# Attention block on one core: the fourth unit's scores moved ahead of the next tiles' projections

## The edit

For k > 0, TensorE computes scores(k, 3) right after scores(k, 2) (and the expert products, where there are any), ahead of the projections of the next pair; for k = 1 the key projection goes between the two. Key, value and query projections then form one run of 72 products. VectorE adds the mask of unit 3 and takes its maxima right after those of unit 2, and its row sums stand between the rotations of keys and of the first queries. GpSimd shifts unit 3 right after unit 2, and normalises it ahead of the low part of the keys. ScalarE takes both exponentials before it copies the values. The body for k = 0 keeps its order.

```diff
@@ GpSimd, body(k), k > 0
                     shift(k, 2)
+                    shift(k, 3)
                     x1_low(k - 1, 1)
                     normalise(k, 2)
                     rope_sum(n, 0)
-                    shift(k, 3)
+                    normalise(k, 3)
                     k_low(n)
                     k_blocks_low(n, 0, 0)
                     rope_sum(n, 1)
-                    normalise(k, 3)
                     q_low(n, 1)
                     rope_sum(n, 2)
                     k_blocks_low(n, 0, 1)
@@ ScalarE, body(k), k > 0
                     exps(k, 2)
+                    exps(k, 3)
                     value_high(n)
                     k_high(n)
                     k_blocks_high(n, 0)
-                    exps(k, 3)
                     k_blocks_high(n, 1)
                     q_high(n, 1)
@@ VectorE, body(k)
                 add_mask(k, 2)
                 row_max(k, 2)
+                if k > 0:
+                    add_mask(k, 3)
+                    row_max(k, 3)
                 if pair(k - 2):
                     finish(k - 2, 1)
                 o_low(k, 0)
@@
                 row_inverses(k, 2)
                 if k > 0:
                     rope(n, 0)
-                    add_mask(k, 3)
-                    row_max(k, 3)
+                    row_sums(k, 3)
+                    row_inverses(k, 3)
                     rope(n, 1)
-                row_sums(k, 3)
-                row_inverses(k, 3)
+                if k == 0:
+                    row_sums(k, 3)
+                    row_inverses(k, 3)
                 rope(n, 2)
@@ TensorE
-            def project_kv(n):
+            def project_keys(n):
                 pe.wait_ge(sm["hT_l"], 2 * n + 2)
                 if n > 1:
                     pe.wait_ge(sm["x1_sum"], 2 * (n - 2) + 1)
                 elif n == 1:
                     pe.wait_ge(sm["rope_terms"], 9)
                 project(n, b_q[0][:, 0:2 * P], D)
+
+            def project_values(n):
                 project(n, b_q[0][:, 2 * P:4 * P], D + P).then_inc(sm["kv_done"], 1)
+
+            def project_kv(n):
+                project_keys(n)
+                project_values(n)
@@ TensorE, body(k)
                 scores(k, 2)
                 if pair(k - 2):
                     add_experts(k - 2, 1)
+                if k == 1:
+                    project_keys(n)
+                if k > 0:
+                    scores(k, 3)
                 if k == 0:
                     project_q_part(n, 2, 0)
                     scores(k, 3)
@@
                 else:
-                    project_kv(n)
-                    scores(k, 3)
+                    if k > 1:
+                        project_keys(n)
+                    project_values(n)
                     project_q(n, 1)
                     project_q(n, 2)
                     output_layers(p, 0, 0)
```

## The program it belongs to

```python
h = einsum('bct,bcd->bdt', x, weights[condition])      # per sequence
q, k, v = h @ Wq.T, h @ Wk.T, h @ Wv.T                 # 32, 8, 8 heads of 16
scores = rope(q) @ rope(k).T / sqrt(16) + causal_mask
x = x + (softmax(scores) @ v) @ Wo.T
base = x @ W.T + 2 * sum over top-2 experts of gate * (x @ A.T) @ B.T
out = x + base @ (Wf + sum_e coeff_e * scale_e * Bf_e @ Af_e).T + bias
```

## Baseline

| what | before |
|---|---|
| median time, us | 295.87 |
| the profiled execution's own time, us | 299.32 |
| span of the profiled execution, us | 297.3 |
| TensorE products busy (share of the span) | 286.7 us (96%) |
| TensorE weight loads | 270.1 us (91%) |
| VectorE | 203.8 us (69%) |
| GpSimd | 185.2 us (62%) |
| ScalarE | 132.8 us (45%) |
| granted TensorE clock, mean | 0.994 |

### Its profile

How to read it: one execution, slowest core, us unless ns; L and a number is a source line. 1 busy time by engine, 2 the same in 40 slices (tenths; PEclk the granted TensorE clock), 3 DMA queues, 4 the chain that set the end, 5 groups by cost and what they waited for, 6 DMA issues and landing times.

```text
span 297.3 us, 6359 instructions
## 1 busy us (share of the span) xinstructions
PE 286.7 (96%) x2266; PEld 270.1 (91%) x2266; DVE 203.8 (69%) x489; ACT 132.8 (45%) x289; POOL 185.2 (62%) x176
## 2 busy tenths in 40 slices
PE   5999799999999999999999999999999999999995
PEld 4489699888998999999999999999999998998994
DVE  1289787856785669675867488667957585748554
ACT  1388263755283246433562437333643465234221
POOL 4068679957695838674894569484867388475010
PEclk9999889999999999999999999999999999999999
DMA  7970442033202150123202230215012200203011
GB/s 220 386 271 1 161 116 51 1 64 94 62 2 33 40 154 30 26 47 109 76 20 53 93 91 2 33 40 177 9 26 47 73 36 21 53 2 106 35 37 71
DMA packets 34433, 22.06 MB, mean 74 GB/s; under 512 B 21602, under 2 KB 28386, under 8 KB 34274
## 3 DMA queue, kind: packets, MB, share of 16 engines
q1 hardware_dynamic: 32146, 17.68, 21.0%
q10 hardware_dynamic: 2128, 3.96, 4.0%
q0 software_dynamic: 128, 0.02, 0.0%
HBM read 16.40 MB, written 5.24 MB: 73 GB/s over the span
## 4 chain that ended last, share of the span: by engine, by line
PE 76%; POOL 10%; DVE 7%; ACT 2%; issue 2%; DMA 2%; DVEq 0%; SPq 0%; POOLq 0%
PE b_qkv L1069 29%; PE b_out L1069 17%; PE b_s L1069 9%; PE b_po L1179 4%; PE b_mix L1082 4%; POOL q_sum L344 3%; POOL QT_lo L323 3%; PE b_s L1164 2%; PE b_po L1164 2%; PE b_out L1245 2%; PE b_out L1253 2%; POOL wqkv_raw L328 2%; POOL Kbd_lo L363 2%; DMA cw<-cs_dram 2%; PE b_out L1243 1%
## 5 line engine op out<-in xcount | busy, mean ns | idle before, releaser
L328 POOL TENSOR_TENSOR wqkv_raw<-wqkv_raw,rowmax 128x512 f32<-128x512 f32 x32 | 33.6, 1051 | 62.7 <-DVE rowmax L760 62.7
L1069 PE MATMUL b_qkv<-hT_hi,wqkv_hi 128*128 128x256 f32 x192 | 53.9, 281 | 0.0
L1069 PE MATMUL b_qkv<-hT_lo,wqkv_hi 128*128 128x256 f32 x192 | 53.6, 279 | 0.0
L1069 PE MATMUL b_qkv<-hT_hi,wqkv_lo 128*128 128x256 f32 x192 | 53.6, 279 | 0.0
L546 ACT ACTIVATE wqkv_raw<-wqkv_raw 128x512 f32<-128x512 f32 x32 | 20.2, 630 | 58.6 <-POOL wqkv_raw L328 58.6
L333 POOL TENSOR_TENSOR wqkv_raw<-wqkv_raw,rowinv 128x512 f32<-128x512 f32 x32 | 34.1, 1068 | 5.2 <-DVE rowinv L768 5.1
L1069 PEld LDWEIGHTS b_qkv<-hT_hi,wqkv_hi 128*128 128x128 f32 x192 | 36.1, 188 | 0.6 <-DVE hT_lo L713 0.5
L1069 PEld LDWEIGHTS b_qkv<-hT_hi,wqkv_lo 128*128 128x128 f32 x192 | 36.6, 190 | 0.0
L1069 PEld LDWEIGHTS b_qkv<-hT_lo,wqkv_hi 128*128 128x128 f32 x192 | 36.1, 188 | 0.0
L363 POOL TENSOR_TENSOR Kbd_lo<-kT_lo,const 128x512 fp32r<-128x512 f32 x32 | 33.6, 1059 | 0.6
L754 DVE TENSOR_TENSOR wqkv_raw<-b_s,const 128x512 f32<-128x512 f32 x32 | 22.1, 692 | 16.0 <-PE b_s L1069 15.6
(11 more groups left out here) (195 smaller groups left out, 782.3 us busy)
## 6 DMA issues: line engine op xcount, KB each, us to landing
xt<-x_dram SPq DMA_DIRECT2D x16, 256.0 KB, 3.7
wfull<-xT_dram SPq DMA_DIRECT2D x8, 512.0 KB, 3.5
out_dram<-afbf_sb SPq DMA_DIRECT2D x16, 256.0 KB, 2.1
wqkv_raw<-wqkv_dram ACTq DMA_DIRECT2D x3, 512.0 KB, 6.2
w2b_raw<-w2b_dram SPq DMA_DIRECT2D x2, 640.0 KB, 7.1
afbf_sb<-afbf_dram ACTq DMA_DIRECT2D x2, 512.0 KB, 5.1
wfull<-wf_dram SPq DMA_DIRECT2D x1, 1024.0 KB, 5.4
w2b_raw<-wo_dram ACTq DMA_DIRECT2D x1, 1024.0 KB, 5.8
```

Source lines behind the costliest of these rows:

```text
L328: nc.gpsimd.tensor_tensor(att[:, u % 2], att[:, u % 2], m, ALU.subtract).then_inc(sm["shifted"], 1)
L1069: last = nc.tensor.matmul(dst, a, b, start=(first and c == 0 and n == 0), stop=(final and c == len(chunks) - 1 and n == 2))
```

## Expected

The prediction took TensorE as the bound, busy 96% of the span. It summed 5 x 0.08 + 4 x 0.15 + 2 x 0.4 = 1.8 us onto 295.87, about 297.3, lowered to 296.9 us for overlapping holes; range 294.6 to 299.0 us.

## On the chip

Slower: a run takes 1.4% more time than it did.

The changed kernel took 300.84 us (median; 300.42 to 302.63), beside 296.44 us before: a ratio of 1.0142, 95% interval [1.0096, 1.0188], so 4.2 us slower, with 2.8 to 5.6 us in the interval. The prediction had 296.9 us and 299.0 us as its upper end.

A forecast was written before the change was run, and what follows sets the result against it.

The forecast's parts named there:

- GpSimd's chain: Six changed bodies: chain ends 0.3 to 0.4 us later, opening holes of 0.1 to 0.2 us in four, 0.4 in two.
- the slack ahead of the next scores: From GpSimd's last low query part (155.95 us) to the next scores (156.41 us): under half a microsecond to spare.
- The mask wait: Fourth scores wait for the mask add: a hole under 0.1 us in five bodies, covered by key projection in the first.
- The first body: Unit 3's mask and maximum push VectorE's key rotation back about 1 us; no cost to TensorE was given for this.
- holes that swallow one another: Terms summed to 1.8 us, about 297.3 us; some holes were taken to overlap, so the forecast became 296.9 us.
- The rival of the prediction: Unit 3's softmax before GpSimd's query work ends that chain earlier: half of 2.7 us returns, 294.5 us; no separate chance given.

## Looking back

### Why the prediction was too low

The change cost 4.2 us by the times, and 3.40 us by the trace in the stretch from the third scores of the first changed body to the next pair's scores at the end of the last. The main cause is GpSimd's order: with unit 3's normalising moved ahead, GpSimd stands 0.73 us waiting for ScalarE in the middle body, and its last low query part, for which the next scores wait, ends about 0.5 us later in each of the four middle bodies. Putting this one instruction back gave 2.12 us, and the kernel took 1.0047 [1.0009, 1.0086] of the time before in place of 1.0142. Two smaller causes are the fourth scores' wait for the mask add (a PSUM bank of their own for these scores gave 1.45 us back) and the order of the first changed body (0.99 us, of which some 0.5 is GpSimd's normalising again). With all three closed the kernel took 0.9964 [0.9918, 1.0010] of the time before. The prediction forecast slower and named the first two, but it came to +1.0 us, with 299.0 us as its end.

1. **GpSimd's chain: right in kind, and the slack ahead of the next scores was misread. This is the larger of the steps that failed.** The prediction said that unit 3's normalising had filled the time in which GpSimd waits for ScalarE's high query part, and that about 0.5 us of wait would show; it was 0.73 us. It then set a lateness of 0.3 to 0.4 us against a slack of under half a microsecond, and priced what was left at 0.1 to 0.2 us in each of four bodies and 0.4 us in two, 1.4 us in all. The lateness was 0.50 to 0.52 us in the four. The slack was all but absent. It had been taken from 155.95 us, the end of GpSimd's last low part, to 156.41 us, where the chain starts the next scores; but 156.41 us is the drawn end of the expert product ahead, and the first product of the next scores started at 156.25 us, 0.30 us after the low part. In the changed kernel, where these scores wait for that low part, they still start 0.25 or 0.26 us after its end. So some 0.05 us could be lost without a price (0.04 to 0.10 in the four bodies), and the delay showed nearly whole: the four bodies grew by 0.40 to 0.48 us where 0.15 was allowed, and the other two by 0.91 and 0.59 us where 0.4 was.

2. **The mask wait: read as covered, and it was not.** The prediction set the end of the mask add (139.60 us) beside the end of the expert products (139.66 us) and allowed under 0.1 us in each of five bodies, 0.4 us in all. With another PSUM bank for these scores, and so no wait, 1.45 us came back, 0.29 us a body. Again a drawn end was the wrong mark. Where nothing is waited for, the next product starts 0.17 us after the start of a 328-column one, long before the drawn end 0.34 us after that start, and its weights are loaded 0.15 us ahead of it; from these figures I estimate that the mask would have to be there some 0.3 us before that drawn end. The Trainium skill says in TensorE: Matmul & The Clock Gate, Step-by-step: what each phase is for, that TensorE pulls weight loads ahead of products in flight; the traces agree (the load starts 0.15 us before its product where nothing is waited for), and show that the wait takes this lead away (0.01 us). It also says in Perfetto Trace Analysis, Matmuls, that independent groups should rotate through different PSUM banks so that the emptying of one overlaps the next; the run with another bank agrees, with 1.45 us. That in the first of the six bodies the key projection covers this wait was right: with the other bank that body stayed at 19.17 us (19.14 without).

3. **The first body: seen, and not followed to its end.** The prediction noted that the key rotation on VectorE comes about 1 us later, but gave its effect on TensorE no price. The second query projection writes where the keys lay, so it waits for that rotation. In the first changed body it waited 0.75 us, and that body took 19.14 us for 18.23. The rotation was late because ScalarE took unit 3's exponential ahead of the copy of the values, for which VectorE stood idle 0.67 us before it could begin:

```profile
77.98 0.63 ACT L546 ACTIVATE wqkv_raw<-wqkv_raw 128x512 f32<-128x512 f32 x1 [1.45 <-POOL wqkv_raw L328]
78.51 0.35 ACT L506 COPY vT<-b_qkv 128x256 f32<-128x256 f32 x1
78.96 0.42 DVE L745 TENSOR_TENSOR rope_cos<-b_qkv,const 128x256 f32<-128x256 f32 x1 [0.67 <-ACT vT L506]
80.34 0.38 PE L1073 MATMUL b_qkv<-hT_hi,wqkv_hi 128*128 128x256 f32 x1 [0.75 <-DVE rope_sin L748]
```

   Read in the changed kernel's timelines of ScalarE, VectorE and TensorE: the exponential ends at 78.61 us, the copy is done after it, then comes the rotation, then the projection, 1.02 us after the start of the product before it. But this wait is not the whole of the body's loss. With GpSimd's normalising alone put back, TensorE still waited here, for 0.89 us, and the body took 18.64 us:

```profile
81.55 0.39 PE L1073 MATMUL b_qkv<-hT_hi,wqkv_hi 128*128 128x256 f32 x1 [0.89 <-DVE rope_sin L748]
```

   So of the 0.91 us by which this body grew, 0.50 is GpSimd's normalising. The 0.41 us that are left go to the late rotation, by the chain of that kernel, which runs from the exponential through copy, rotation and this projection to the next scores; no run takes the rotation's lateness away by itself. With all of this body in its old order it took 18.23 us again.

4. **The sum, and holes that swallow one another: wrong in the main.** The terms give 1.8 us, and 295.87 + 1.8 is 297.7 us, not the 297.3 that stands there; so 0.8 us and not 0.4 was taken off on the way to 296.9 us. In the bodies 2 to 6 nothing was swallowed. GpSimd's work on unit 3 starts from the mask add that follows the fourth scores, so a gap ahead of these scores delays that chain too, and the two losses come one after the other: closing the mask wait left the time from the last expert products to the next scores at 1.27 us (1.31 us before), and in the three bodies where the kernels can be compared at the same pace of the projections, both together gave back what each gave alone to within 0.04 us. Only in the first body did two losses share time, as said.

5. **The run of 72 products brings nothing that the traces show.** In the middle body the keys', values' and queries' products took 2.73 + 5.66 = 8.39 us in two runs before and 8.16 us in one run of 72 after. That is not the joining: the two runs went at different paces (see the end), and a run of 72 at the slower pace took 8.48 us. In the changed kernel the pace did not show in the time either: its body with 8.48 us took 18.82 us, like those with 8.17, since GpSimd set their length. With all gaps closed the stretch took 177.79 us for 178.21 before; a gain of that size is not shown by the times.

The rival of the prediction, that unit 3's earlier softmax would let GpSimd end sooner, did not come true in the changed kernel: GpSimd's last low part came 0.50 us or more later in every body. With all three gaps closed it came 0.21 to 0.23 us sooner than in the kernel before in three of the six bodies (17.77 us after the first product of the third scores for 17.98 in the last). So there may be something in it once no wait is opened; no run separates it from the pace of the projections.

### What to carry to other kernels

On an engine that does nothing but follow a chain, an instruction that stands between two halves of a round trip to another engine is worth its place: before moving it, ask what the engine will wait for in the slot it leaves. Read slack from the first product in the timeline and not from a merged chain, whose pieces can begin at a drawn end, and take off what passes between the release and the start (0.25 us from GpSimd's drawn end here). A wait counts as covered on TensorE only if its release comes before the next product could start, a start-to-start step after the last one, and its weights before that; the last product's drawn end is too late a mark. Price a moved operation on every later reader in each special body (first, last), not only in the steady one. And when edits are tested one by one, look where in the kernel each gives its time back before adding them up.

### What the runs showed of the hardware that was not expected

Two paces of the same products. At a granted clock of 1.00 (2.4 GHz) the 128x256 projections followed each other on average either every 113.5 ns or every 117.8 ns, and one pace held through a whole run of them: 72 products took 8.16 to 8.18 us or 8.48 us, and in the kernel before the 48 query products took 5.65 or 5.66 us in five bodies and 5.44 us in the first. Of the five runs of 72 in a kernel, one was slow in the changed kernel and one with the first body in the old order, none with the bank of their own, and three each with the normalising put back and with all three edits. The Trainium skill gives 262 cycles for 256 columns as an isolated gap, an estimated 109 ns at full clock (TensorE: Matmul & The Clock Gate, Back-to-back issue gap); both paces lie above it. What chooses the pace stays open. A slow run costs 0.3 us where TensorE sets the length of the body (18.72 us for 18.41 with the normalising put back), and nothing where GpSimd does (18.82 us for 18.82 in the changed kernel).
